# Another order of the steps, the PSUM banks and the batch places in a software-pipelined decoder layer

## The edit

The three order lists of the loop, those of the head's end and those of the tail are replaced by others: the same steps with the same instructions, in another order, with other banks, and for some steps another batch place (a different split of them over head, loop and tail). In the loop `norm.1.0` and `norm.1.1` stand elsewhere for GpSimd, `norm.2.0` stands behind `stat.2.1` instead of ahead of `stat.2.0`, and `turn.3.0` is taken out from beside `turn.3.1`. TensorE's 230 repeated waits ahead of its program, on a semaphore that has long its value, become 212. The loop's lists and that line, without those of head and tail:

```diff
 LOOP_ORDER_TEXT = """
-rms+ pv.1.0:1 skA.1:4357 tr0.0.0-:6 qs0.0.2-:0 pv0.1-:4 pv.1.1:1 tr0.1.0-:3 qs0.1.2-:7 proj.1.0:1 norm.2.0
-proj.1.1:3 stat.2.0 pv0.0-:0 tr0.0.2-:4 tr0.0.3-:3 tr0.1.3-:1 tr0.1.2-:2 turn.0+:5 turn.2.0:7 turn.2.1:6 pv0.2-:2
-q1.2:4 pv0.3-:6 qs2.1:3541 q0.1+:2 qs2.0:0673 wo.0-:2 wo.1-:7 q0.0+:2 q0.3+:7 qs0.0.1+:6 turn.1.0-:1 mt.2:3
-turn.1.1-:0 sk2.0:3257 k1-:0 stat.2.1 q1.1-:3 sk2.1:5672 stat.1.0- ln.2 ln.1- pv.2.0:0 qs0.0.0+:3 qsB.1-:5614
-norm.0+ pv.2.1:7 v1-:2 proj.2.0:0 qsB.0-:6173 proj.2.1:0 stat.1.1- qs0.1.1+:5 norm.1.0- norm.1.1- q0.2+:2 qsA-:4106
-stat.3.0 norm.2.1 turn.3.0:5 turn.3.1:7 qs0.1.0+:3 tr0.0.1+:5 h.2:7 norm.3.0 h.0:5 stat.3.1 h.3:1 tr0.1.1+:6
-qs0.0.3+:4 h.1:7 norm.3.1 mt.1-:2 qs0.1.3+:0 skB-:2615 f2.0:7 skA.0-:1563 f2.1:7
+norm.0+ rms+ tr0.1.0-:7 pv.1.0:5 skA.1:6214 pv0.1-:5 qs0.1.2-:7 qs0.0.2-:0 pv.1.1:6 stat.2.0 pv0.0-:4 stat.2.1
+proj.1.0:3 proj.1.1:0 tr0.0.3-:1 tr0.0.2-:0 turn.0+:6 tr0.1.2-:1 tr0.1.3-:3 turn.2.0:7 turn.2.1:2 pv0.2-:1 q1.2:0
+pv0.3-:7 qs2.1:4251 q0.1+:6 qs2.0:7043 wo.0-:6 wo.1-:1 q0.3+:5 qs0.0.1+:2 turn.1.0-:6 q0.0+:1 mt.2:0 turn.1.1-:3
+stat.1.0- sk2.0:1470 k1-:5 q1.1-:3 sk2.1:4170 pv.2.0:6 norm.2.0 qs0.0.0+:2 ln.1- qsB.1-:5173 pv.2.1:6 v1-:0
+proj.2.0:4 stat.1.1- qsB.0-:7362 proj.2.1:4 ln.2 qs0.1.1+:1 stat.3.0 norm.2.1 turn.3.0:0 q0.2+:5 qsA-:2743
+turn.3.1:5 tr0.0.0+:1 tr0.0.1+:6 tr0.1.1+:0 h.3:5 norm.1.0- h.2:7 h.0:4 norm.1.1- h.1:2 qs0.1.3+:5 norm.3.0 mt.1-:3
+qs0.0.3+:6 qs0.1.0+:0 stat.3.1 norm.3.1 skB-:4371 f2.0:2 skA.0-:4531 f2.1:0
 """
 
 
 
 ACT_ORDER_TEXT = """
-pv.1.0 skA.1/0 skA.1/1 skA.1/2 skA.1/3 qs0.0.2 pv.1.1 pv0.1 tr0.1.0 tr0.0.0 qs0.1.2 tr0.0.2 pv0.0 tr0.1.3 tr0.1.2
-turn.2.0 turn.2.1 tr0.0.3 turn.0 pv0.2 q1.2 pv0.3 qs2.1/0 q0.1 qs2.1/3 qs2.0/2 qs2.0/1 qs2.1/2 qs2.0/0 qs2.0/3
-qs2.1/1 ln.2 q0.3 q0.0 mt.2 turn.1.0 turn.1.1 qs0.0.1 sk2.0/2 sk2.0/0 sk2.0/1 sk2.0/3 k1 q1.1 sk2.1/0 sk2.1/1 pv.2.0
-sk2.1/3 sk2.1/2 qs0.0.0 pv.2.1 qsB.1/2 qsB.1/1 qsB.1/0 v1 qsB.1/3 qsB.0/1 qsB.0/0 qs0.1.1 qsB.0/2 qsB.0/3 turn.3.0
-turn.3.1 qsA/1 tr0.0.1 qsA/3 qsA/0 qsA/2 ln.1 q0.2 tr0.1.1 mt.1 qs0.1.0 skB/1 skB/2 skB/3 qs0.0.3 skA.0/3 skA.0/2
-skB/0 skA.0/0 skA.0/1 qs0.1.3
+tr0.1.0 pv.1.0 skA.1/0 skA.1/2 skA.1/3 skA.1/1 pv0.1 qs0.1.2 pv.1.1 qs0.0.2 tr0.0.3 tr0.0.2 tr0.1.2 turn.2.0
+turn.2.1 pv0.0 turn.0 tr0.1.3 pv0.2 q1.2 pv0.3 qs2.1/0 q0.1 qs2.1/1 qs2.1/3 qs2.1/2 qs2.0/2 qs2.0/1 qs2.0/3 qs2.0/0
+ln.2 q0.3 turn.1.0 q0.0 mt.2 turn.1.1 qs0.0.1 sk2.0/0 sk2.0/1 sk2.0/3 sk2.0/2 k1 q1.1 sk2.1/1 sk2.1/2 pv.2.0 sk2.1/3
+sk2.1/0 qs0.0.0 pv.2.1 qsB.1/2 qsB.1/3 v1 qsB.1/0 qsB.1/1 qsB.0/0 qsB.0/3 qsB.0/1 turn.3.0 qs0.1.1 q0.2 qsB.0/2
+turn.3.1 qsA/1 qsA/2 qsA/0 qsA/3 ln.1 tr0.0.1 tr0.1.1 tr0.0.0 mt.1 qs0.1.3 skB/2 skB/1 skB/3 skB/0 qs0.1.0 skA.0/0
+skA.0/2 skA.0/1 skA.0/3 qs0.0.3
 """
 DVE_ORDER_TEXT = """
-pv.1.0 rms qs0.0.2/0 norm.0 qs0.0.2/1 pv.1.1 pv0.1 qs0.1.2/0 proj.1.0 stat.2.0 proj.1.1 qs0.1.2/1 stat.2.1 norm.2.0
-norm.2.1 turn.2.0 turn.2.1 turn.0 pv0.2 pv0.0 qs2.1/0 qs2.1/3 pv0.3 qs2.0/2 qs2.1/1 qs2.0/1 qs2.1/2 qs2.0/0 wo.0
-qs2.0/3 stat.1.0 norm.1.0 wo.1 stat.1.1 ln.2 norm.1.1 qs0.0.1/0 turn.1.0 turn.1.1 qs0.0.1/1 qs0.0.0/0 pv.2.0 qsB.1/1
-qsB.1/2 qsB.1/3 pv.2.1 qsB.1/0 qs0.0.0/1 proj.2.0 stat.3.0 qsB.0/1 qsB.0/0 qsB.0/3 qs0.1.1/0 proj.2.1 qsB.0/2
-stat.3.1 qs0.1.1/1 norm.3.0 norm.3.1 qsA/1 turn.3.0 turn.3.1 qs0.1.0/0 qsA/3 qsA/2 qsA/0 h.2/0 h.0/0 h.2/1 h.3/0
-ln.1 h.3/1 h.0/1 h.1/0 h.1/1 qs0.0.3/0 qs0.1.3/0 qs0.1.0/1 qs0.0.3/1 f2.0 f2.1 qs0.1.3/1
+rms pv.1.0 qs0.1.2/0 norm.0 qs0.0.2/0 qs0.1.2/1 pv.1.1 qs0.0.2/1 proj.1.0 stat.2.0 proj.1.1 stat.2.1 norm.2.0
+norm.2.1 pv0.1 turn.2.0 turn.2.1 turn.0 pv0.0 pv0.2 qs2.1/0 qs2.1/3 pv0.3 qs2.1/1 qs2.0/2 qs2.1/2 qs2.0/0 wo.0
+qs2.0/1 stat.1.0 qs2.0/3 norm.1.0 wo.1 stat.1.1 qs0.0.1/0 norm.1.1 ln.2 turn.1.1 turn.1.0 qs0.0.1/1 qs0.0.0/0 pv.2.0
+qsB.1/0 qsB.1/2 qsB.1/3 pv.2.1 qs0.0.0/1 qsB.1/1 proj.2.0 stat.3.0 qsB.0/0 qsB.0/3 norm.3.0 qsB.0/1 qs0.1.1/0
+proj.2.1 stat.3.1 qsB.0/2 norm.3.1 qs0.1.1/1 qsA/1 turn.3.0 turn.3.1 qsA/2 qsA/3 qsA/0 h.3/0 h.3/1 h.2/0 h.0/0 ln.1
+h.0/1 h.2/1 h.1/0 qs0.1.3/0 h.1/1 qs0.1.3/1 qs0.1.0/0 qs0.1.0/1 qs0.0.3/0 f2.0 f2.1 qs0.0.3/1
 """
...
             pe.wait_ge(consts_made, 9)
 
 
-            for _ in range(230):
+            for _ in range(212):
                 pe.wait_ge(consts_made, 9)
 
             def take_bank(u, j=0):
```

More of the change, by code:

```diff
@@ L114 @@
 ka.7.1.9@0:0 va.7.0.0@0:1 va.7.0.1@0:2 va.7.0.2@0:3 va.7.1.0@0:4 va.7.1.1@0:5 va.7.1.2@0:6 va.7.2.0@0:7 va.7.2.1@0:0
[L115 to L121, removed]
+va.7.2.2@0:1 va.7.3.0@0:2 va.7.3.1@0:3 va.7.3.2@0:4 va.7.4.0@0:5 va.7.4.1@0:6 va.7.4.2@0:7 turn.0@0:6 ln.1@0
+q0.1@0:4 q0.0@0:2 qs0.0.1@0:5 qs0.1.0@0:1 q0.2@0:7 qs0.1.1@0:6 qs0.0.0@0:0 q0.3@0:3 tr0.1.0@0:2 tr0.1.1@0:5
+tr0.0.1@0:6 turn.0@1:7 tr0.0.0@0:3 qs0.1.2@0:0 qs0.0.3@0:2 qs0.1.3@0:4 pv0.0@0:6 pv0.1@0:3 qs0.0.2@0:1 q0.1@1:0
+tr0.1.3@0:7 tr0.0.3@0:5 tr0.1.2@0:2 tr0.0.2@0:1 pv0.3@0:4 pv0.2@0:3 qs0.0.1@1:1 qs0.1.1@1:7 wo.0@0:4 wo.1@0:3
+turn.1.0@0:5 q0.0@1:6 turn.1.1@0:6 qs0.0.0@1:3 k1@0:2 q1.1@0:6 q0.3@1:0 norm.0@0 qsB.1@0:6452 rms@1 qsB.0@0:7310
+stat.1.0@0 qsA@0:6142 norm.1.0@0 tr0.1.1@1:5 stat.1.1@0 qs0.1.0@1:2 tr0.0.1@1:7 v1@0:0 qs0.1.3@1:3 qs0.0.3@1:6
+mt.1@0:4 skB@0:4130 skA.0@0:5721 tr0.0.0@1:0 norm.0@1 norm.1.1@0 q0.2@1:4
 """
@@ L139 @@
 ka.7.0.6@0 ka.7.1.0@0 ka.7.1.2@0 ka.7.1.4@0 ka.7.1.6@0 va.7.0.0@0 va.7.0.2@0 va.7.1.0@0 va.7.1.2@0 va.7.2.0@0
[L140 to L145, removed]
+va.7.2.2@0 va.7.3.0@0 va.7.3.2@0 va.7.4.0@0 va.7.4.2@0 w.13@0 turn.0@0 w.12@0 q0.1@0 q0.0@0 qs0.0.1@0 qs0.1.0@0
+q0.2@0 qs0.1.1@0 qs0.0.0@0 q0.3@0 tr0.1.0@0 tr0.0.1@0 turn.0@1 tr0.0.0@0 tr0.1.1@0 qs0.1.2@0 qs0.0.3@0 qs0.1.3@0
+pv0.1@0 qs0.0.2@0 tr0.1.3@0 tr0.0.3@0 tr0.1.2@0 tr0.0.2@0 pv0.0@0 q0.1@1 pv0.3@0 pv0.2@0 qs0.1.1@1 qs0.0.1@1
+turn.1.0@0 q0.0@1 turn.1.1@0 qs0.0.0@1 k1@0 q1.1@0 q0.3@1 qsB.1@0/1 qsB.1@0/3 qsB.1@0/0 qsB.0@0/2 qsB.0@0/0
+qsB.0@0/3 qsB.1@0/2 qsB.0@0/1 qsA@0/3 qsA@0/0 qsA@0/1 qsA@0/2 ln.1@0 qs0.1.3@1 mt.1@0 v1@0 tr0.1.1@1 qs0.1.0@1
+tr0.0.1@1 skB@0/1 skB@0/0 skB@0/2 skB@0/3 skA.0@0/0 skA.0@0/3 skA.0@0/1 skA.0@0/2 qs0.0.3@1 tr0.0.0@1 q0.2@1
 """
@@ L163 @@
 ka.7.0.1@0 ka.7.0.3@0 ka.7.0.5@0 ka.7.0.7@0 ka.7.0.8@0 ka.7.0.9@0 ka.7.1.1@0 ka.7.1.3@0 ka.7.1.5@0 ka.7.1.7@0
[L164 to L167, removed]
@@ L168 @@
-turn.1.0@0 turn.1.1@0 qs0.0.0@1/0 qs0.1.1@1/1 w.12@0 qsA@0/3 qsA@0/0 qs0.1.0@1/1 qsA@0/1 qsA@0/2 qsB.1@0/3 qsB.1@0/0
-qs0.0.0@1/1 qsB.1@0/2 qsB.1@0/1 qsB.0@0/0 qsB.0@0/1 qsB.0@0/3 qsB.0@0/2 ln.1@0 qs0.0.3@1/0 qs0.0.3@1/1 qs0.1.3@1/0
-qs0.1.3@1/1
+ka.7.1.8@0 ka.7.1.9@0 va.7.0.1@0 va.7.1.1@0 va.7.2.1@0 va.7.3.1@0 va.7.4.1@0 turn.0@0 qs0.0.1@0/0 qs0.1.0@0/0 rms@1
+qs0.1.1@0/0 qs0.1.0@0/1 qs0.0.0@0/0 qs0.0.1@0/1 qs0.1.1@0/1 norm.0@1 qs0.0.0@0/1 qs0.1.2@0/0 qs0.0.3@0/0 turn.0@1
+qs0.1.3@0/0 qs0.1.2@0/1 qs0.0.3@0/1 qs0.0.2@0/0 qs0.1.3@0/1 pv0.1@0 qs0.0.2@0/1 w.13@0 pv0.0@0 pv0.3@0 pv0.2@0
@@ L171 @@
+qs0.0.1@1/0 wo.0@0 stat.1.0@0 qs0.1.1@1/0 norm.1.0@0 wo.1@0 stat.1.1@0 turn.1.0@0 norm.1.1@0 qs0.0.1@1/1 turn.1.1@0
+qs0.0.0@1/0 qs0.0.0@1/1 w.12@0 qs0.1.1@1/1 qsB.1@0/1 qsB.1@0/3 qsB.1@0/0 qsB.0@0/2 qsB.0@0/3 qsB.0@0/0 qsB.1@0/2
+qsB.0@0/1 qsA@0/3 qsA@0/0 qsA@0/2 qsA@0/1 qs0.1.3@1/0 ln.1@0 qs0.1.0@1/0 qs0.1.3@1/1 qs0.1.0@1/1 qs0.0.3@1/0
+qs0.0.3@1/1
 """
 TAIL_ORDER_TEXT = """
-tr0.0.0@1:4 pv.1.0@0:2 ln.2@0 rms@2 skA.1@0:6735 norm.2.0@0 pv0.1@1:2 stat.2.0@0 stat.2.1@0 tr0.1.0@1:0 qs0.1.2@1:4
-pv.1.1@0:6 tr0.1.3@1:1 qs0.0.2@1:2 proj.1.0@0:5 turn.0@2:3 proj.1.1@0:1 ln.1@2 tr0.0.3@1:7 pv0.0@1:0 norm.2.1@0
@@ L175 @@
[L175 to L189, removed]
@@ L190 @@
-f2.1@2:6 norm.3.1@2
+pv.1.0@0:2 rms@2 skA.1@0:3570 tr0.1.0@1:1 norm.2.0@0 stat.2.0@0 qs0.1.2@1:2 pv0.1@1:6 pv.1.1@0:7 turn.0@2:4
+qs0.0.2@1:3 proj.1.0@0:0 stat.2.1@0 tr0.1.3@1:2 proj.1.1@0:5 tr0.0.3@1:2 pv0.0@1:7 tr0.1.2@1:1 tr0.0.2@1:5
+turn.2.0@0:0 turn.2.1@0:2 pv0.2@1:5 q1.2@0:1 pv0.3@1:3 qs2.1@0:4512 q0.1@2:6 qs2.0@0:3704 wo.0@1:6 norm.2.1@0
+wo.1@1:7 q0.0@2:5 q0.3@2:1 stat.1.0@1 qs0.0.1@2:3 turn.1.0@1:7 mt.2@0:5 turn.1.1@1:6 sk2.0@0:0524 stat.1.1@1 k1@1:6
+q1.1@1:7 sk2.1@0:5041 pv.2.0@0:6 norm.1.0@1 qs0.0.0@2:2 qsB.1@1:7513 pv.2.1@0:4 v1@1:0 proj.2.0@0:2 qsB.0@1:7460
@@ new lines @@
+tr0.0.0@2:5 norm.3.0@0 proj.2.1@0:2 q0.2@2:1 turn.3.0@0:5 qs0.1.1@2:0 qsA@1:3427 turn.3.1@0:6 tr0.0.1@2:5 stat.3.0@0
+h.3@0:6 h.2@0:1 norm.0@2 h.0@0:0 tr0.1.1@2:7 qs0.1.0@2:2 h.1@0:6 mt.1@1:3 norm.1.1@1 qs0.0.3@2:5 skB@1:1473
+stat.3.1@0 f2.0@0:0 qs0.1.3@2:2 skA.0@1:6470 f2.1@0:3 pv.1.0@1:6 ln.2@2 skA.1@1:7054 tr0.1.0@2:1 qs0.0.2@2:3
+norm.3.1@0 qs0.1.2@2:7 pv.1.1@1:6 stat.2.0@1 pv0.0@2:2 ln.2@1 proj.1.0@1:1 tr0.1.2@2:4 proj.1.1@1:3 tr0.0.2@2:7
+pv0.1@2:5 pv0.2@2:7 turn.2.0@1:6 turn.2.1@1:3 tr0.0.3@2:1 tr0.1.3@2:0 stat.2.1@1 stat.1.0@2 norm.2.0@1 q1.2@1:3
@@ new lines @@
+pv0.3@2:4 qs2.1@1:1502 qs2.0@1:4736 wo.0@2:1 wo.1@2:2 turn.1.0@2:7 mt.2@1:0 turn.1.1@2:5 sk2.0@1:6342 k1@2:5
+stat.1.1@2 q1.1@2:0 norm.1.0@2 sk2.1@1:4372 pv.2.0@1:6 norm.2.1@1 qsB.1@2:5103 pv.2.1@1:4 proj.2.0@1:4 qsB.0@2:0762
```

(30 more changed lines are left out.)

38 lines of the change are left out of this document (21 added, 17 removed).

## The computation

```python
# first layer
normed = hidden_states * jax.lax.rsqrt(var + EPS) * norm_w
q = split_heads(normed @ wq)
k = split_heads(key_value_states @ wk)
v = split_heads(key_value_states @ wv)
scores = jnp.einsum('bhqd,bhkd->bhqk', q, k)
attn = jax.nn.softmax(scores.astype(jnp.float32), axis=-1).astype(scores.dtype)
ctx = jnp.einsum('bhqk,bhkd->bhqd', attn, v)
...
return hidden_states + attn_out
# second layer
h = _mha(_ln(x, ln1_g, ln1_b), _ln(x, ln1_g, ln1_b), mq_w, mq_b, mk_w, mk_b, mv_w, mv_b, causal=True)
x = x + h @ m_proj_w + m_proj_b
h = _mha(_ln(x, ln2_g, ln2_b), x_e, cq_w, cq_b, ck_w, ck_b, cv_w, cv_b, causal=False)
x = x + h @ c_proj_w + c_proj_b
h = jax.nn.relu(_ln(x, ln3_g, ln3_b) @ f_w1 + f_b1) @ f_w2 + f_b2
return x + h
```

## The kernel as it stood

| | before |
|---|---|
| device time, median of 3 runs | 4985.88 us (4983.53 to 4986.44) |
| profiled execution | 4985.86 us, span 4984.1 us |
| PE busy | 4801.7 us (96%) |
| PEld busy | 3896.2 us (78%) |
| ACT busy | 3932.9 us (79%) |
| DVE busy | 3063.4 us (61%) |
| POOL busy | 538.1 us (11%) |
| in the loop, 2500 to 3500 us: PE, ACT, DVE busy | 977.53, 837.74, 640.64 us of 1000 |
| in the end, 4500 to 4984 us: PE busy | 432.09 us of 484 |

### Its profile

One profiled execution on the slowest core, in us unless ns is written; L12 is line 12 of the kernel. 1 busy time (PEld: TensorE's weight loads), 2 busy tenths in 40 slices (PEclk: granted clock), 3 DMA queues, 4 the chain that ended last, 5 costly groups with the idle time before them and its releaser, 6 DMA issues.

```text
span 4984.1 us, 142324 instructions
## 1 busy us (share of the span) xinstructions
PE 4801.7 (96%) x47160; PEld 3896.2 (78%) x47160; DVE 3063.4 (61%) x8003; ACT 3932.9 (79%) x16437; POOL 538.1 (11%) x845
## 2 busy tenths in 40 slices
...
GB/s 227 215 159 24 18 25 25 25 18 27 25 23 20 27 25 23 20 27 25 22 21 27 25 19 24 27 25 18 25 26 26 18 25 26 26 18 25 25 19 7
DMA packets 219919, 181.12 MB, mean 36 GB/s; under 512 B 111312, under 2 KB 203920, under 8 KB 219856
## 3 DMA queue, kind: packets, MB, share of 16 engines
...
## 4 chain that ended last, share of the span: by engine, by line
issue 61%; PE 26%; POOL 8%; DVE 3%; ACT 1%; POOLq 0%; DMA 0%; DVEq 0%; SPq 0%
PE ps L1398 7%; PE ps L1400 6%; PE ps L1399 6%; POOL xr L919 3%; POOL small L904 3%; PE ps L1594 3%; PE ps L1512 2%; POOL x L925 2%; DVE z L1183 1%; DVE stats L1161 1%; PE ps L1406 1%; DVE x L1298 1%; ACT ps L952 0%; PE ps L1611 0%; DVE mv L1165 0%
## 5 line engine op out<-in xcount | busy, mean ns | idle before, releaser
L952 ACT ACTIVATE ps<-ps,negmax 128x77 f32<-128x77 f32 (+2 forms) x6144 | 2082.7, 380 | 64.9 <-DVE negmax L1197 64.9
L952 ACT ACTIVATION_READ_ACCUMULATOR ps<-ps,negmax 128x1 f32 x6144 | 1526.4, 257 | 0.0
L1197 DVE TENSOR_REDUCE negmax<-ps 128x4 f32<-128x308 f32 (+2 forms) x1792 | 932.1, 561 | 575.6 <-PE ps L1502 380.2
L904 POOL TENSOR_TENSOR small<-small 128x1 f32<-128x1 f32 (+1 forms) x448 | 265.8, 593 | 3974.7 <-DVE small L1174 2137.1
L1041 ACT ACTIVATE probs<-ps 128x512 f32<-128x512 f32 x768 | 396.5, 604 | 321.0 <-PE ps L1583 321.0
L1502 PE MATMUL ps<-k0bd,q0T 128*128 128x154 f32 x2048 | 360.4, 298 | 0.1
L932 ACT COPY probs<-ps 77x512 f32<-77x512 f32 x512 | 286.8, 590 | 62.1 <-PE ps L1545 62.0
L1502 PEld LDWEIGHTS ps<-k0bd,q0T 128*128 128x128 f32 x2048 | 289.8, 191 | 27.0 <-issue 25.9
L1398 PE MATMUL ps<-hi_f,coTh 128*128 128x256 f32 x1024 | 303.4, 296 | 2.5 <-DVE coTl L1332 2.5
L1398 PE MATMUL ps<-zTh,hi_f 128*128 128x256 f32 x1024 | 300.8, 294 | 4.3 <-DVE zTl L1192 3.1
L1398 PE MATMUL ps<-xTh,hi_wq 128*128 128x256 f32 x1024 | 300.7, 294 | 4.3 <-issue 4.3
...
## 6 DMA issues: line engine op xcount, KB each, us to landing
keys_of<-kring SPq DMA_DIRECT2D x128, 154.0 KB, 1.9
k0bd<-keys_of SPq DMA_DIRECT2D x128, 154.0 KB, 3.2
...
```

The source lines that it names most:

```text
L904: nc.gpsimd.tensor_tensor(rstd[:, stage, ts], veps[:, stage, ts], minus_half[:, ts], ALU.pow).then_inc(rstd_ready[stage], 1)
L952: ins = nc.scalar.activation(scores, scores, ACT.Exp, bias=negmax[w][:, t, h:h + 1], accum_out=sums[w][:, t, h:h + 1])
L1197: nc.vector.tensor_reduce(dst, bank(s)[:, 0:heads * width].rearrange("p (h k) -> p h k", h=heads), AX_X, ALU.max, negate=True).then_inc(ma ...
```

## Forecast, written ahead of the run

TensorE was taken to bound the loop, so only its stalls could change: 0.9 - 0.2 - 0.15 = 0.55 us a turn, times 61 is 34 us, giving 4952 us, 8 times in 10 within 4895 to 5010.

## Timing with the edit

Change in run time: +0.51%.

The changed kernel takes 5011.06 us (median of 5 runs), before it is 4985.88 us in the same comparison: ratio 1.0051, 95% interval 1.0035 to 1.0067. It is slower by half a per cent. One of the five runs took 7246.78 us at a granted clock of 0.58, the others had 0.99; it is left out of the ratio. The profiled execution took 5008.37 us, span 5006.5 us.

The account below looks back on a forecast made before the run.

Parts of the forecast that it names:

- Third norm: Cross-attention to MLP: norming tile 0 alone and transposing it earlier readies tile 1 about 0.9 us sooner; 0.9 us a turn gained.
- The wait for normed rows: TensorE's transposes in the loop: 30.5 us on weight loads, 15.5 on matmuls within 14 turns, up to 2.2 us a turn.
- Second norm: GpSimd's add and a division leave tile 1's way, 0.8 us sooner; a 1.01 us product moves ahead: net 0.2 us lost.
- The maxima's transpose: In the loop, it now waits on a logarithm step behind the first norm: 0.1 to 0.2 us lost, summed as 0.15.
- The 18 waits fewer: TensorE's repeated waits ahead of its program, 230 to 212: worth under 1 us.
- The tail: After the loop, where TensorE idles 52 us of 484: may move by 10 us either way.
- The strongest way to the other side: GpSimd's four 0.72 us adds between third-norm powers and less cover at second norm delay VectorE: 0.5 us a turn, 5016 us.

## Looking back

### Why the prediction was wrong

It forecast 4952 us and faster at 66%; measured were 5011.06 us, just above its range of 4895 to 5010 and on the other side.

**The main cause.** The third norm's stretch, from TensorE's first projection of the cross-attention to its first MLP product, grew from 9.80 to 10.23 us a turn. A whole turn grew by 0.50 us (71.51 to 72.01), which made 28.5 us over the loop. VectorE sets this stretch. From its first residual addition to the last split of the turned rows (the split makes the low half of the operand that the MLP product takes) it does the same twenty instructions in both kernels almost without a pause, in 8.74 us before and 9.18 us after, and the first MLP product starts 0.14 us behind the split in both. Of the twenty only the two norms changed their length: 0.91 and 0.40 us before, 0.93 and 0.81 us after, 0.43 us together. In the new order GpSimd's additions of rows (0.73 us each) run beside both of them, in the old one beside the first alone.

That the loss is not in the rearranged first stretch of the turn (up to the transposes of the second norm) is shown by a run of the changed kernel with that stretch, and the transposing step that had left it, back in the order of before: it took 5017.0 us, and the third norm's stretch 10.30 us with no more work in it than before. Another run put back the old order of the third norm too and left GpSimd's order as changed. There the norms took 0.91 and 0.40 us again; but a bank of that edit made TensorE wait 1.47 us a turn behind them, so its 5079.7 us do not show that the time comes back. That the longer norms cost these 0.43 us is thus read from the traces, where the sum comes out, and not shown by a time.

**Third norm, forecast as a gain of 0.9 us a turn: the step that failed.** Norming tile 0 by itself and turning it early was to bring tile 1 forward by 0.9 us. It brought 0.05 us (7.37 us from the first addition to the second normed tile before, 7.32 after). VectorE works in its own order: the norm that was put ahead of the second addition takes 0.93 us there, and the addition came 0.75 us later behind the first. Behind it only 0.80 us were saved, as the second norm took 0.81 us there and not the 0.40 us of before. TensorE waited 0.66 us for tile 0 at the new place. And the estimate ended at the normed rows: the division that no longer stands ahead of them stands behind them now, ahead of both splits, so that from the second normed tile to the last split it takes 1.87 us instead of 1.37. The transposes behind the turn were to cover the split; they did not, as the MLP product started 0.14 us behind it as before. The wait for normed rows, of which the forecast said that all is on the path, did fall by 10.5 us in 14 turns on the weight loads, and the turn grew all the same.

**Second norm, forecast as 0.2 us lost.** The first stretch took 14.19 us instead of 14.02, so the net came out, near enough. That the chain gets shorter was right: from the first matmul of the projection to the second turned tile 5.97 us before and 5.32 after, 0.65 us less against 0.8 forecast. But the shortening is the division that left the chain (0.66 us); GpSimd's addition of 0.72 us was not on it (before, it ended 1.5 us ahead of the second tile's power, which began 0.08 us behind VectorE's variance). The projection itself started later, 8.87 instead of 8.05 us of the turn: the product with the values that was moved ahead of it took 1.36 us there, 1.01 before, as TensorE then waits for a split, while a transposing step of 0.50 us had left. The stretch does not follow the work in it: with the old order and without that step it took 14.09 us, with the step 14.16, and in the changed order with another transposing step moved further back in it 14.23.

**The maxima's transpose, forecast as 0.15 us lost,** cost nothing that lasts: from the first layer's output products to the keys of the self-attention, which holds it, TensorE takes 11.98 us, before 12.00. The 18 waits fewer did nothing, as forecast: with 230 of them the changed kernel took 5010.2 us. The tail, with the loop's last turn, gave 4.0 us back, within the 10 us allowed, and the head 2.2 us.

**Banks, not in the sum.** The prediction did not look at the bank digits. The changed kernel puts scores, projection and transposes into one bank one after the other, and TensorE waits there for a division and an addition. Another bank for the projection alone gave 5000.3 us: 0.22 us a turn, in the stretch behind (from the second norm's transposes to the next projection), while the waits of 1.12 us themselves only moved to the normed rows. So nearly half of the turn's 0.50 us could be had by one bank, though that stretch had not grown (29.69 us, before 29.67).

The strongest way to the other side was given as 5016 us, by VectorE being late on account of GpSimd's four additions between two powers. The time is near, the mechanism is another: the second power started 0.08 us after VectorE's variance, so GpSimd was not late. What grew was VectorE's norms beside its additions.
